# One attention kernel: the product with v issued at one tile of a pair instead of two

**Profiler page.** The page is one execution under the profiler, slowest core; times in us unless marked ns, Lnnn a source line. Parts: engine busy times, 40 slices in busy tenths (PEclk is TensorE's granted clock), DMA queues, the critical chain, the costliest instruction groups (busy, mean ns, idle before and its releaser), DMA issues.

```text
span 757.6 us, 21087 instructions
## 1 busy us (share of the span) xinstructions
PE 728.6 (96%) x6080; PEld 560.1 (74%) x6080; DVE 608.9 (80%) x1650; ACT 641.3 (85%) x1539; POOL 178.3 (24%) x147
## 2 busy tenths in 40 slices
PE   7899999989999899998999999998999989999997
PEld 7667777767777677776777777776777777777775
DVE  5888878878788788877889778886888868797875
ACT  2698989879898798987899788997988979888995
POOL 1213222132411223221232311324122232121300
PEclk9999999999999999999999999999999999999999
DMA  6764466544466454566445565454565444655520
GB/s 208 173 150 117 99 161 141 138 109 109 126 141 161 106 122 109 128 163 143 106 113 129 132 142 139 107 130 114 131 145 133 116 111 117 168 112 118 133 59 29
DMA packets 48283, 96.36 MB, mean 127 GB/s; under 512 B 9872, under 2 KB 11152, under 8 KB 48016
## 3 DMA queue, kind: packets, MB, share of 16 engines
q1 hardware_dynamic: 47168, 93.36, 50.9%
q10 hardware_dynamic: 976, 1.31, 0.6%
HBM read 19.14 MB, written 8.39 MB: 36 GB/s over the span
## 4 chain that ended last, share of the span: by engine, by line
PE 88%; issue 5%; ACT 4%; DVE 1%; DMA 1%; POOL 0%; DVEq 0%; ACTq 0%; POOLq 0%
PE ps_turned L665 30%; PE ps_mixed L682 16%; PE ps_scores L649 15%; PE ps_misc L705 12%; PE ps_misc L716 11%; ACT probs L333 2%; PE ps_misc L698 2%; PE ps_misc L691 2%; ACT probsT L343 1%; DMA x_in<-in_x_dram 1%; DVE masked L453 0%; PE ps_scores L821 0%; PE ps_scores L644 0%; PE ps_scores L682 0%; PE ps_misc L849 0%
## 5 line engine op out<-in xcount | busy, mean ns | idle before, releaser
L453 DVE CUSTOM_DVE_ANT_0 masked<-ps_scores,mask 128x512 f32<-128x512 f32 x512 | 347.1, 685 | 129.2 <-PE ps_scores L649 85.2
L333 ACT ACTIVATE probs<-masked,negmax 128x512 f32<-128x512 f32 x512 | 371.6, 727 | 43.6 <-DVE negmax L453 26.0
L665 PE MATMUL ps_turned<-ident,probs 128*128 128x128 f32 x2048 | 319.4, 279 | 6.6 <-ACT probsT L343 5.8
L665 PEld LDWEIGHTS ps_turned<-ident,probs 128*128 128x128 f32 x2048 | 246.0, 142 | 103.1 <-issue 53.4
L343 ACT COPY probsT<-ps_turned 128x512 f32<-128x512 f32 x384 | 223.0, 581 | 48.6 <-PE ps_turned L665 46.4
L649 PE MATMUL ps_scores<-stack 128*128 128x512 f32 x508 | 218.2, 429 | 13.8 <-issue 12.9
L682 PE MATMUL ps_mixed<-probsT,v 128*32 128x256 f32 x2016 | 134.9, 385 | 0.0
L294 POOL TENSOR_TENSOR attnT<-attn_full,attnT 128x512 fp32r<-128x512 f32 x31 | 40.1, 1294 | 319.5 <-DVE attnT L511 319.5
L649 PEld LDWEIGHTS ps_scores<-stack 128*128 128x128 f32 x508 | 97.2, 191 | 23.6 <-issue 14.8
L333 ACT ACTIVATION_READ_ACCUMULATOR probs<-masked,negmax 128x1 f32 x512 | 99.7, 195 | 0.0
L286 POOL TENSOR_TENSOR split<-full,split 128x512 fp32r<-128x512 f32 x60 | 78.4, 1317 | 69.7 <-DVE split L479 69.7
(11 more groups left out here) (57 smaller groups left out, 498.5 us busy)
## 6 DMA issues: line engine op xcount, KB each, us to landing
stack<-split SPq DMA_DIRECT2D x512, 128.0 KB, 2.4
x_in<-in_x_dram SPq DMA_DIRECT2D x16, 512.0 KB, 3.3
residual<-in_x_dram SPq DMA_DIRECT2D x16, 512.0 KB, 3.3
out_dram<-residual SPq DMA_DIRECT2D x32, 256.0 KB, 2.9
probsT<-in_adj_dram ACTq DMA_DIRECT2D x1, 1024.0 KB, 9.4
probsT<-in_L_gnn_Wq_dram SPq DMA_DIRECT2D x1, 256.0 KB, 4.6
probsT<-in_L_gnn_Wk_dram SPq DMA_DIRECT2D x1, 256.0 KB, 7.0
probsT<-in_L_gnn_Wv_dram SPq DMA_DIRECT2D x1, 256.0 KB, 4.9
```

The lines of the kernel that those rows point to most:

```text
L333: act.activation(probs[:, w % RING], masked[:, w % RING], ACT.Exp, scale=-1.0, bias=negmax[:, w:w + 1], accum_out=sums[:, par, w:w + 1]).t ...
L453: dve.tensor_tensor_reduce(out=masked[:, w % RING], in0=ps_scores[:, w % SCORE_BANKS], in1=mask[:, r], scale=-1.0, scalar=HUGE, op0=ALU.ad ...
L665: last = pe.transpose(ps_turned[:, u % 2, k], probs[:, u % RING, k * P:k * P + P], ident[:])
```

**Timings so far.**

- median of 3 runs: 756.45 us (756.43 to 756.62)
- span of the profiled execution: 757.6 us
- TensorE busy (matmul): 728.6 us, 96%
- TensorE weight loads: 560.1 us, 74%
- ScalarE busy: 641.3 us, 85%
- VectorE busy: 608.9 us, 80%
- GpSimd busy: 178.3 us, 24%
- chain that ended last: TensorE 88%, issue 5%, ScalarE 4%
- product with v, L682: 134.9 us busy, 2016 records

**Computes.**

```python
h = jnp.maximum(_layernorm(x, axis=-1), 0.0)
q = (h @ Wq + bq).reshape(b, n, H, HD)
k = (h @ Wk + bk).reshape(b, n, H, HD)
v = (h @ Wv + bv).reshape(b, n, H, HD)
scores = jnp.einsum('bqhd,bkhd->bhqk', q, k) / jnp.sqrt(jnp.float32(HD))
scores = scores + (1.0 - adj)[None, None, :, :] * -1000000000.0
attn = jax.nn.softmax(scores, axis=-1)
out = jnp.einsum('bhqk,bkhd->bqhd', attn, v).reshape(b, n, d)
return x + out @ Wo + bo
```

**Patch.** The product's four key blocks are issued together at tile 4 of the following eight, ahead of that tile's transposition, where before blocks 0 and 1 were issued at tile 4 and blocks 2 and 3 at tile 7. Only the place in TensorE's list changes; the count of instructions and what each computes stay. The last pair of the last image, which has its own code, is untouched.

```diff
 RECIP_1, TURN_H, Q_0, K_0, OUT_0, OUT_1, RECIP_0, Q_1, K_1, V_0, V_1 = 0, (1, 2), 3, 4, 5, 6, 7, 8, 9, 10, 11
-MIX_AT = (4, 4, 7, 7)
+MIX_AT = (4, 4, 4, 4)
 RECIP_AT = (20, 1)
```

**Predicted.** The prediction took TensorE to bound the stretch, ScalarE close behind. 12.8 us saved less 10.4 given back made a net 2.4 us faster: 754 us, range 745 to 766, with faster by over 0.2% at 0.49.

**Outcome.** The kernel now needs 1.2% more time.

The kernel became slower: 765.55 us, median of four runs (762.32 to 768.16), against 756.54 us (756.43 to 756.72) in the same comparison. The ratio is 1.0115, with a 95% interval of 1.0077 to 1.0153. The profiled execution spans 765.2 us, against 757.6 before. In later comparisons the kernel before itself ran from 752.83 to 759.25 us, so single times carry a few microseconds of noise.

A forecast was written before the change was run, and what follows sets the result against it.

The forecast's parts named there:

- The saving: At each pair's product, joining two groups of 16 matmuls saves 0.15 to 0.3 us, 0.2 likeliest; 12.8 for 64 pairs.
- The wait behind tile 4: Between tiles 4 and 8: 0.5 us waiting for ScalarE's copy of tile 6, 0.15 more; 10.4 us for 16 images.
- in the other pairs tiles with projections give ScalarE room, and I expect little there: Pairs other than the one at tiles 4 and 7: little wait expected, nothing entered in the sum.
- the room: ScalarE's slack in tiles with projections; its windows showed 8.11 of 8.70, 7.93 of 9.10 and 7.75 of 8.50 us.
- The strongest counter-case: All 64 pairs: VectorE and ScalarE fall behind, costing TensorE 0.4 us, returning 0.2; about 769 us; over 0.2% slower: 0.35.
- The loop's edge: At the loop's edge TensorE idles 2.30 us; the prediction left this as it is, with no term in the sum.

**Why the prediction was wrong.**

**The outcome and its main cause.** The prediction said 754 us, 745 to 766, with faster as the likeliest. Measured were 765.55 us against 756.54: slower by 1.15%, inside the range near its edge, but the time moved the other way. The main cause is that moving the second half of the product from tile 7 to tile 4 of every eight leaves VectorE and ScalarE without work while TensorE runs one long block, and takes away the pause in which VectorE above all used to catch up in the stretch with few projection matmuls, from tile 28 of one image to tile 12 of the next. In the two traces, with the time from one pair's product to the next called a step, 15 steps from tile 4 to 12 grew by 8.19 us in sum and seven steps from tile 28 to the next 4 by 4.34; all others together fell by 4.70. Behind the product of tile 28 VectorE's next mask comes 3.88 us after the product's start in place of 3.01, and so it does with the product joined at tile 28 alone. With ScalarE's copies cut to half, the changed kernel still took 760.93 us. With VectorE's copies and its other side work halved too it took 745.53, the step from tile 28 to the next 4 falling from 12.26 to 11.13 us.

**The saving was there, and larger than the forecast's 0.2 us.** The forecast took 0.2 us a pair, of a range of 0.15 to 0.3, from the dearer entry into and exit from a group of 16 matmuls. With ScalarE's copies halved, the step from tile 12 to 20 was 10.97 us with two halves and 10.68 joined: 0.29 us, at the top of that range. For the 63 pairs that the change touches that would be 18.3 us (the forecast counted 64 and 12.8). Since the steps grew by 7.83 us in sum all the same, the waits gave back some 26 us by this estimate, where the forecast had 10.4: about 12.5 from tile 4 to 12, 6.4 in the seven steps from 28 to the next 4, 6.3 in the two kinds between, the rest at the loop's edge. That the total came within 12 us of the forecast is two errors of opposite sign and not a sum that held. The Trainium skill, "TensorEngine Tiling (Array Packing)", section "Key Properties", says that changing the tiling mode drains TensorE. The rows fit this: the product is recorded as 128*32 and the transposition as 128*128, and the weight load of the transposition behind a product is preceded by 0.41 us of idle loading, where in dense tiles without a product none is shown. No run separates the change of mode from the rest of entry and exit. Joining leaves one change there and back in place of two.

**The wait behind tile 4 was right in place and near in size, but on the wrong engine.** The forecast gave 0.65 us an image: 0.5 for tile 8's transposition, waiting for ScalarE's copy of tile 6, and 0.15 for ScalarE's pace behind it and VectorE's copy of tile 5. The step from tile 4 to 12 grew by 0.47 us net, which with the saving of 0.29 is 0.76 us of wait. The forecast's net, 0.65 less 0.2, was 0.45. The trace has tile 7 waiting for VectorE's copy (0.50 us of weight loading) and tile 8 for ScalarE's (0.22). Halving ScalarE's copies gave back only 0.16 us of the 0.76, and shortening VectorE's by 0.27 us another 0.25; so the larger part is VectorE's copy of tile 5. With the product joined at tile 4 alone, the step was 10.94 us and the kernel took 760.26 us, ratio 1.0068.

**The step that failed: "in the other pairs tiles with projections give ScalarE room, and I expect little there."** It counted the pair that ends at the next tile 4 among these. That stretch has two joined projection pieces at tile 28 and then the light tiles 0 to 3. Its step should have fallen by 0.29 us and grew by 0.51 in the median, from 11.46 to 11.97. What was missed is VectorE. At tile 28 it had no scores for 2.28 us (1.67 before), and then two takings of v, the reciprocals and the normalisation to do between its masks. Its spreading of the reciprocals, 0.43 us alone and up to 1.55 us beside a GpSimd instruction, now adds to the step in full: six of the seven steps took 11.18 us plus its length, where before a spreading up to 0.99 us was hidden (11.30 us, or 10.31 plus its length). With ScalarE's copies halved the seven steps were the same 11.18 us plus its length; with VectorE's side work halved they were shorter by 1.13 in the median. So it is VectorE's lag, not ScalarE's room, that the forecast put at nothing there. The step from tile 12 to 20 kept only 0.06 us of its 0.29 as well, because ScalarE's copies held it: with them halved the full 0.29 came out. Only the step from 20 to 28 kept most, 0.22 us.

**Why the room was overrated.** The forecast read ScalarE at 8.11 of 8.70 us, 7.93 of 9.10 and 7.75 of 8.50 and took that as room. These windows began behind the light tiles. Cut from tile 4 to tile 12, the same profile shows ScalarE busy for 10.46 of 10.46 us. Fullness alone did not tell what a wait would cost, though: with ScalarE's copies halved that step stayed 10.46 us with two halves and was 10.77 for 10.93 joined.

**The strongest counter-case named the mechanism but not the place.** It had every pair lose 0.4 us alike, for 769 us. With the product joined only at tiles 12 and 20 the kernel took 754.74 us against 756.06, ratio 0.9990 (0.9968 to 1.0011), and both steps there were shorter. The loss sits where TensorE has few projections. Even so no gain is proven in that run: the steps from tile 28 to the next 4, whose code was untouched, took back 2.21 us of it.

**The loop's edge was left out of the sum, and it is not constant.** With the product joined only at tile 28 the kernel took 768.34 us, ratio 1.0145, more than the full change. Of the growth of its trace, 9.40 us lie in the steps with the edge: TensorE's idle gaps there sum to 20.45 us in place of 12.94, and at one of them it then ran 6.2 us at a granted clock of 0.50 (1.2 GHz), in place of 4.0 us at 0.57. The changed kernel's edges summed to 1.67 us less than before's in its profile, with one of six idle for 3.77 us. Why the gap is longer with this one join, and not with all, is open.

**What to carry to other kernels.**

When the bounding engine shows no waits, cut the windows at the places the change moves, not at round points: an average of 85% on the next engine can hold a stretch at 100%, and there filler work of the bounding engine is what pays for the others. Before joining two pieces of work to save a switch, ask which engines idle during the longer piece, what side work they have behind it, and whether the tiles behind it are long enough for them to recover. A wait booked to a copy can belong to the engine two steps up the chain; halving that engine's side work tells it.

**What was not expected of the hardware.**

- In the profile before, the idle of TensorE at the loop's edge was 1.93 to 2.32 us in each of six passes. It reached 4.31 us with the product joined at tile 28, for the same number of instructions. The Trainium skill, "Runtime: NRT & Kernel Launch", section "Instruction fetch mechanics", says that a taken branch out of the instructions held forces a fetch before execution goes on. The rows do show "issue" ahead of the first scores of a pass, but no run separates a fetch from other causes.
- Behind such a gap the granted clock was 0.50 for 6.2 us (gap 3.8 us, joined at tile 28 alone) or 0.57 over 4 us (gap 2.3 us, before), while the profiled execution with the product joined at tile 4 alone, with gaps of about 2 us at its six edges, kept a mean of 1.0. Within the profile before, the shortest gap (1.93 us) was followed by a stretch at 0.50 and the longest (2.32 us) by none.
- With product blocks between 128*128 work, the second 16 records of a joined block took 0.86 us and a separate 16 took 1.18.
- VectorE's copy that spreads the reciprocals (128x512 f32) took 0.43 us in every case without a GpSimd instruction beside it, and 0.43 to 1.55 us with one. Where it began during one GpSimd instruction and outlasted it, it ended 0.28 to 0.29 us after that instruction did, in 155 of 156 cases over seven traces (all but the one with VectorE's side work halved). So it looks held up until GpSimd is done; no run takes GpSimd away to show it.
